# Graph attention with an expert layer: in each attention slot, all products with p_hi first, those with p_lo last

**Profiler page.** How to read it: one execution, slowest core, us unless ns; L and a number is a source line. 1 busy time by engine, 2 the same in 40 slices (tenths; PEclk the granted TensorE clock), 3 DMA queues, 4 the chain that set the end, 5 groups by cost and what they waited for, 6 DMA issues and landing times. The chain is left out here.

```text
span 1788.0 us, 32074 instructions
## 1 busy us (share of the span) xinstructions
PE 1663.1 (93%) x9332; PEld 1369.2 (77%) x9333; DVE 1547.1 (87%) x3584; ACT 1264.4 (71%) x2105; POOL 799.8 (45%) x581
## 2 busy tenths in 40 slices
PE   3899999999999999999999947899999999999994
PEld 3687777877877877877778826788888888888883
DVE  5999989989989889899899786788888888888883
ACT  3458668577776876686686635777887887887883
POOL 1000004413521441342244256777767766676775
PEclk9999999999999999999999977999999999999997
DMA  7743324435244344334233266566665665665654
GB/s 245 248 150 103 118 72 154 134 115 164 87 136 137 100 143 145 102 128 142 95 107 107 86 224 208 113 111 103 125 105 100 124 107 100 124 108 95 127 82 50
DMA packets 149454, 224.63 MB, mean 126 GB/s; under 512 B 14448, under 2 KB 117488, under 8 KB 149104
## 3 DMA queue, kind: packets, MB, share of 16 engines
q1 hardware_dynamic: 96656, 152.64, 26.6%
q0 software_dynamic: 52704, 70.83, 22.6%
HBM read 131.53 MB, written 91.87 MB: 125 GB/s over the span
## 5 line engine op out<-in xcount | busy, mean ns | idle before, releaser
L635 PE MATMUL acc<-arena 128*128 128x512 f32 x3072 | 774.9, 404 | 30.4 <-DVE arena L1036 28.2
L635 PEld LDWEIGHTS acc<-arena 128*128 128x128 f32 x3072 | 571.2, 189 | 173.1 <-DVE arena L1036 28.1
L1743 POOL DMA_INDIRECT out<-bytes,token x280 | 465.3, 1662 | 199.7 <-issue 107.5
L575 POOL DMA_INDIRECT lists<-xrow,pos x224 | 286.3, 1278 | 547.3 <-DVE xrow L1253 483.0
L819 ACT ACTIVATE arena<-q,faint 128x1024 fp32r<-128x1024 f32 x256 | 294.1, 1149 | 125.6 <-DVE q L1029 124.2
L1029 DVE SCALAR_TENSOR_TENSOR q<-r_row,bent,bytes 128x1024 f32<-128x1024 f32 x256 | 326.1, 1274 | 2.5 <-DMA r_row<-row_terms 2.2
L1036 DVE SCALAR_TENSOR_TENSOR arena<-q,faint,arena 128x1024 fp32r<-128x1024 f32 x256 | 326.7, 1276 | 0.0
L1826 ACT ACTIVATE relu<-ps_a,bias 128x512 f32<-128x512 f32 x280 | 193.4, 691 | 71.4 <-DVE bias L1867 39.1
L1900 DVE TENSOR_TENSOR a_lo<-relu,a_hi 128x512 fp32r<-128x512 f32 x280 | 192.5, 688 | 38.0 <-ACT a_hi L1828 29.9
L1828 ACT ACTIVATE a_hi<-ps_a,bias 128x512 fp32r<-128x512 f32 x280 | 191.9, 685 | 0.0
L1791 PE MATMUL ps_y<-arena,a_hi 128*128 x1120 | 182.1, 284 | 0.0
(11 more groups left out here) (243 smaller groups left out, 2473.2 us busy)
## 6 DMA issues: line engine op xcount, KB each, us to landing
bytes<-lists SPq DMA_DIRECT2D x70, 520.0 KB, 4.9
xbuf<-x SPq DMA_DIRECT2D x56, 512.0 KB, 4.1
xres<-x SPq DMA_DIRECT2D x32, 512.0 KB, 5.1
xrow<-adjT SPq DMA_DIRECT2D x32, 512.0 KB, 5.3
out<-xres SPq DMA_DIRECT2D x32, 512.0 KB, 3.1
xT_tok<-xT SPq DMA_DIRECT2D x56, 256.0 KB, 3.6
r_row<-row_terms SPq DMA_DIRECT2D x16, 512.0 KB, 4.4
out<-bytes,token POOLq DMA_INDIRECT x280, 3.9
```

The lines of the kernel that those rows point to most:

```text
L575: pool.indirect_dma_start(A["lists"], bass.IndirectOffsetOnAxis(ap=pos_of(g)[:, u, k:k + 1].bitcast(U32), axis=0), rows_of(n)[:, u % QUAD, ...
L635: done = pe.matmul(acc[a][:, :], gs[:, s, cols], ps[:, n % PRING, ins], start=(s == 0 and i == 0), stop=(s == SLOTS - 1 and i == 2), skip_ ...
L1743: pool.indirect_dma_start(A["out"], bass.IndirectOffsetOnAxis(ap=token[:, s, h, u:u + 1].bitcast(U32), axis=0), y[:, s, h, u, :], None, bo ...
```

**Timings so far.**

| | before |
|---|---|
| time, median of 3 runs | 1789.89 us (1788.31 to 1790.67) |
| the profiled execution | 1789.84 us, span 1788.0 us |
| mean granted TensorE clock | 0.98 of full speed |
| TensorE products busy | 1663.1 us, 93% of the span |
| of that the attention products, L635 | 774.9 us, 3072 products |
| VectorE busy | 1547.1 us, 87% |
| ScalarE busy | 1264.4 us, 71% |
| attention products, first and last start | 44.1 and 1019.5 us |

**Computes.**

```python
h = jnp.matmul(x, W)
e = jax.nn.leaky_relu(s1[:, :, None] + s2[:, None, :], negative_slope=alpha)
attention = jnp.where(adj[None, :, :] > 0, e, NEG_BIG)
attention = jax.nn.softmax(attention, axis=-1)
h_prime = jnp.matmul(attention, h)
```

**Change tried.** Each slot first waits for p_hi, does the two products with p_hi for all four accumulators, then waits for p_lo and does the four products with p_lo. The count of a finished accumulator moves with its last product. The products are the same twelve, with the same operands.

```diff
             def step(g, s):
                 n = g * SLOTS + s
-                pe.wait_ge(lo_ready, n + 1)
+                pe.wait_ge(hi_ready, n + 1)
                 if g % BH == 0 and s % QUAD == 0:
                     pe.wait_ge(glo_ready, g // BH * (BT // QUAD) + s // QUAD + 1)
-                for ig in range(2):
-                    for k in range(KF):
-                        a = ig * KF + k
-                        if s == 0 and g:
-                            pe.wait_ge(acc_taken, (g - 1) * 4 + a + 1)
-                        cols = slice(k * P, (k + 1) * P)
-                        ins = slice(ig * 512, (ig + 1) * 512)
-                        for i, (gs, ps) in enumerate(((g_hi, p_hi), (g_lo, p_hi), (g_hi, p_lo))):
-                            done = pe.matmul(acc[a][:, :], gs[:, s, cols], ps[:, n % PRING, ins],
-                                             start=(s == 0 and i == 0), stop=(s == SLOTS - 1 and i == 2),
-                                             skip_group_check=True)
-                        done.then_inc(group_done, 1)
+                tiles = [(ig, k) for ig in range(2) for k in range(KF)]
+                for a, (ig, k) in enumerate(tiles):
+                    if s == 0 and g:
+                        pe.wait_ge(acc_taken, (g - 1) * 4 + a + 1)
+                    for i, gs in enumerate((g_hi, g_lo)):
+                        pe.matmul(acc[a][:, :], gs[:, s, k * P:(k + 1) * P], p_hi[:, n % PRING, ig * 512:(ig + 1) * 512],
+                                  start=(s == 0 and i == 0), stop=False, skip_group_check=True)
+                pe.wait_ge(lo_ready, n + 1)
+                for a, (ig, k) in enumerate(tiles):
+                    pe.matmul(acc[a][:, :], g_hi[:, s, k * P:(k + 1) * P], p_lo[:, n % PRING, ig * 512:(ig + 1) * 512],
+                              start=False, stop=(s == SLOTS - 1), skip_group_check=True).then_inc(group_done, 1)
```

**Estimate beforehand.** The prediction took TensorE as almost always busy in attention, with ScalarE's accumulator copies setting its waits at group ends. It summed 1789.9 + 6.7 for late accumulators - 1.5 for surviving removed waits = 1795 us, range 1785 to 1800.

**Effect.** The edit cost 0.51% of the run time.

The changed kernel takes 1798.26 us, median of 6 runs (1796.92 to 1801.38), the kernel before 1790.28 us beside it (1788.31 to 1792.85). The ratio is 1.0051 with a 95% interval of 1.0040 to 1.0062, which is 9.1 us (7.2 to 11.1) on 1790 us; the two medians alone differ by 8.0. The profiled execution took 1796.92 us, its span is 1795.1 us against 1788.0.

A forecast was written before the change was run, and what follows sets the result against it.

The forecast's parts named there:

- late accumulators: At group ends, accumulator 0 complete about 1.4 us later; TensorE waits 0.6 us at 8, 0.15 at 7, 0.9 after last: 6.7 us.
- The waits for p_lo vanish: Inside attention's slots, eight products start before p_lo is there, so nearly all of 12.8 us of TensorE waits should go.
- Little of it reaches the end: Where ScalarE is late, it copies accumulators only from 277.48 on, so TensorE coming 1.8 us sooner waits 1.8 us longer.
- A longer wait at the group's end takes back what was won and costs nothing more: Ahead of a group where ScalarE is late, TensorE waits 1.8 us longer for its copy; no further cost was counted.
- 1.5 us of the removed waits survive: Of the 12.8 us of removed p_lo waits in attention, perhaps 1.5 us should come off the kernel's time.

**Why the prediction came near, and which step it missed.**

The prediction was 1795 us, slower; measured are 1798.26 us, or 9.1 us over the kernel before where 5 were forecast. Direction and range held. The main cause of the measured time is one that the prediction does not have.

**Main cause: TensorE's clock falls behind an idle time that the change gathers in one piece.** Starting ahead of p_lo, the remainder that VectorE makes last, brings TensorE to the end of every second group some 1.8 us sooner, where it stands idle for 2.1 us until ScalarE has copied the accumulators. Behind that, in 4 of 7 places of the trace, the granted clock was 0.52 to 0.55 and a slot's eight products took 3.3 to 3.7 us for 2.1. The four slots cost 6.2 us; the kernel before has one slow slot, which costs 1.6. Next to that stand 3.3 us of late accumulators, which the prediction did have. With seven unread products in that idle time at six group starts, and nothing else changed, the kernel took 1789.92 us, against 1798.93 us for the changed kernel beside it and 1790.23 us for the kernel before. The Trainium skill, page "TensorE: Matmul & The Clock Gate", section "What's actually happening", says that "the default state is throttled, and activity releases the throttle"; the traces agree, with 0.52 granted behind the idle time and 1.00 in the same place once products fill it. The fall is not certain: behind the other 3 of the 7 idle times the slot ran at full rate.

- *The waits for p_lo vanish.* Right in the main: from 100 to 1045 us, 12.8 us of them became 2.9.
- *Little of it reaches the end, since TensorE then waits longer for ScalarE's copies.* Right, nearly to the hundredth: from VectorE's copy of r to the next group 24.53 us before and 24.54 after, with the wait ahead of the group grown from 0.24 to 2.07 us. With the early start alone, the order of before kept in each group's last slot, the kernel took 1788.33 us, a ratio of 0.9999 (0.9990 to 1.0008): nothing won.
- *A longer wait at the group's end takes back what was won and costs nothing more.* This was silent in the sum, and it is the step that failed. I priced 1.8 us of waiting that moved as zero; moved into one piece it cost the clock.
- *Late accumulators: each is complete only with its last product, the ninth to twelfth of the slot, so ScalarE copies late and the next slot waits, 0.6 us at the 8 group ends where ScalarE is in time, 0.15 at the 7 where it is late, 0.9 after the last, 6.7 in all.* The mechanism is right and the size is not. ScalarE is in time at 7 ends and late at 8, the other way round; the loss is 0.47 us at the 7, at most 0.06 us at each late end from the second group's on, and nothing after the last group (3.74 us against 3.73): 3.3 us in all. With the new order alone, each slot waiting for p_lo first, the kernel lost 3.4 us (1.3 to 5.4).
- *1.5 us of the removed waits survive.* Not seen by itself: the ratio of 0.9999 with the early start alone bounds the net gain to 1.8 us at most.

So the nearness of the total is in part luck: 3.4 us too much for the late accumulators stood in for a clock that was left out. The two parts of the change do not add up: 3.4 us for the order alone and -0.2 us for the early start alone make 3.2 us, both together 9.1. What joins them is the last slot. With both, it runs without a stop into the wait for the copies, 2.1 us in one piece; with the early start alone, that slot stops 0.31 us for p_lo first, and 1.51 us are left. Whether it is the stop or the shorter piece that keeps the clock up was not separated.

The traces' terms close. For the changed kernel, 3.3 us of late accumulators and 6.2 of slow slots, less the 1.6 of the kernel before and 1.1 less waiting for a DMA (2.6 us against 3.7), make 6.8 us, where the two spans differ by 7.1. The kernel with its idle time filled still has the late accumulators, yet ends level with the kernel before. Both traces have one slow slot after 100 us, so the clock doesn't make this up; the waits for the DMA do, with 1.1 us against 3.7, 2.6 of the 3.3 us. So not all that the filling took off is the clock's: of the 11.1 us between the traces of the changed kernel run beside it and of the filled one, 6.9 are slow slots (8.4 against 1.5 us) and 2.8 waits for the DMA. Why these waits are shorter was not tested.

**What to carry to other kernels.**

Before an engine is let start earlier, follow it to the next point where it waits: time won ahead of a wait that another engine sets is only moved there. For TensorE, ask besides whether the moved idle time joins another: two short stops may be free where one long one is followed by a slow stretch. And where an order of products delays the completion of the first of several outputs, price it at the place where the next engine takes them up, not by the products.

**What the runs showed of the hardware that was not expected.**

Adding 42 products of 128x512 (seven in six places) to the changed kernel took 9.0 us off its time. The same idle time did not always bring the clock down: in the changed kernel's trace the first slot ran its eight products at full rate after 2.07 us at 278.80 us (2.12 us), and took 3.66 us for them after 2.10 us at 403.88 us. Much shorter waits were followed by a low clock too: in a second trace of the changed kernel, behind 0.63 and 0.20 us of waiting for a DMA at 317 us, with small products between and after, the granted clock was 0.54. Which of these places it strikes differs from execution to execution, and what decides it was not found. Idle times of 1.2 to 1.5 us in the kernel with the early start alone were followed by full rate at all seven such group starts.
